# Remainders of the middle terms: a GpSimd subtraction replaced by a negated rounding and an accumulating transfer

**Profile.** How to read it: one execution, slowest core, us unless ns; L and a number is a source line. 1 busy time by engine, 2 the same in 40 slices (tenths; PEclk the granted TensorE clock), 3 DMA queues, 4 the chain that set the end, 5 groups by cost and what they waited for, 6 DMA issues and landing times.

```text
span 2120.5 us, 30622 instructions
## 1 busy us (share of the span) xinstructions
PE 1998.8 (94%) x9179; PEld 1541.2 (73%) x9179; DVE 1741.6 (82%) x3131; ACT 944.1 (45%) x2987; POOL 723.6 (34%) x1298
## 2 busy tenths in 40 slices
PE   8999996879999999999999999999999999999975
PEld 7777764557777777777777777777777777777754
DVE  5566776698888898888988888898888877889998
ACT  4554432333444444444444444444444444444432
POOL 2343322333333333333333333333333333333331
PEclk9999997999999999999999999999999999999997
DMA  5321110111122112222221222222222222111111
GB/s 164 102 90 60 53 38 23 53 53 60 61 68 68 60 61 68 68 66 63 69 67 60 60 68 68 68 68 68 62 64 62 68 75 61 53 54 60 53 45 38
DMA packets 49556, 136.33 MB, mean 64 GB/s; under 512 B 6314, under 2 KB 6388, under 8 KB 49396
## 3 DMA queue, kind: packets, MB, share of 16 engines
q1 hardware_dynamic: 49396, 134.38, 20.7%
HBM read 118.37 MB, written 15.99 MB: 63 GB/s over the span
## 4 chain that ended last, share of the span: by engine, by line
PE 67%; DVE 21%; POOL 5%; issue 4%; ACT 2%; DMA 0%; DVEq 0%; ACTq 0%; POOLq 0%; SPq 0%
PE banks L550 64%; DVE hist_all L1004 10%; DVE banks L1004 4%; DVE banks L937 2%; POOL mid_lo L1129 2%; DVE end_terms L964 1%; DVE mid_terms L957 1%; PE banks L655 1%; POOL state L1122 1%; DVE mid_terms L958 1%; POOL state L1120 1%; PE banks L600 1%; PE banks L643 1%; DVE factors L987 1%; POOL taken L1102 0%
## 5 line engine op out<-in xcount | busy, mean ns | idle before, releaser
L550 PE MATMUL banks<-end_terms,end_weight 128*128 128x378 f32 (+1 forms) x3072 | 1042.7, 489 | 2.5 <-DVE banks L937 2.3
L1129 POOL TENSOR_TENSOR mid_lo<-mid_terms,mid_hi 128x392 fp32r<-128x392 f32 x512 | 541.8, 1079 | 933.4 <-ACT mid_hi L744 870.1
L550 PEld LDWEIGHTS banks<-end_terms,end_weight 128*128 128x128 f32 x3072 | 575.7, 191 | 347.7 <-issue 10.3
L550 PE MATMUL banks<-mid_hi,w_hi 128*128 128x378 f32 (+1 forms) x1536 | 623.6, 406 | 82.0 <-POOL mid_lo L1129 54.7
L550 PE MATMUL banks<-mid_hi,w_lo 128*128 128x378 f32 (+1 forms) x1536 | 524.2, 341 | 0.0
L550 PE MATMUL banks<-mid_lo,w_hi 128*128 128x378 f32 (+1 forms) x1536 | 523.8, 341 | 0.0
L550 PEld LDWEIGHTS banks<-mid_hi,w_hi 128*128 128x128 f32 x1536 | 294.8, 192 | 135.1 <-issue 49.2
L1004 DVE SCALAR_TENSOR_TENSOR hist_all<-hist_all,factors 128x784 f32<-128x784 f32 x352 | 384.1, 1091 | 7.3
L841 ACT ACTIVATE banks<-banks,conv_bias 128x784 f32<-128x784 f32 x217 | 192.4, 887 | 391.6 <-PE banks L550 391.5
L937 DVE TENSOR_TENSOR banks<-first_product,banks 128x392 f32<-128x392 f32 x256 | 145.6, 569 | 254.8 <-PE banks L550 250.5
L1004 DVE SCALAR_TENSOR_TENSOR banks<-hist_all,factors,banks 128x784 f32<-128x784 f32 x327 | 339.1, 1037 | 6.1
(11 more groups left out here) (88 smaller groups left out, 1259.0 us busy)
## 6 DMA issues: line engine op xcount, KB each, us to landing
end_weight<-end_weights SPq DMA_DIRECT2D x256, 384.0 KB, 3.0
x_in<-in_x SPq DMA_DIRECT2D x32, 392.0 KB, 3.6
out<-hist_all SPq DMA_DIRECT2D x32, 392.0 KB, 4.1
hist_all<-in_L_conv_conv_w SPq DMA_DIRECT2D x8, 576.0 KB, 4.8
end_weights<-hist_all SPq DMA_DIRECT2D x8, 384.0 KB, 4.8
hist_all<-in_L_conv_ih_w SPq DMA_DIRECT2D x1, 48.0 KB
hist_all<-in_L_conv_hh_w SPq DMA_DIRECT2D x1, 48.0 KB
hist_all<-in_L_conv_conv_b SPq DMA_DIRECT2D x1, 4.0 KB
```

The source lines that it names most:

```text
L550: mm = nc.tensor.matmul(bank[:, o0 * HALF:o1 * HALF], w[:, 3 * (m % 2) + row, :], terms[:, m % 2, (o0 + row - 1) * HALF:(o1 + row - 1) * H ...
L1129: nc.gpsimd.tensor_tensor(mid_lo[t.n % 2][:, m, :], mid_terms[t.n % 2][:, m, :], mid_hi[t.n % 2][:, m, :].bitcast(f32), ALU.subtract).then ...
```

**Old kernel.**

| what | us |
| --- | --- |
| median of three runs | 2126.11 (2124.03 to 2128.16) |
| the profiled execution, its own time | 2122.56 |
| its span in the trace | 2120.5 |
| TensorE matmuls busy | 1998.8 (94%) |
| VectorE busy | 1741.6 (82%) |
| ScalarE busy | 944.1 (45%) |
| GpSimd busy | 723.6 (34%), of it 541.8 in the remainders |
| VectorE's share of the chain that ended last | 21%, TensorE's 67%, GpSimd's 5% |

**Computes.**

```python
for idx in range(L):                                   # L = 8
    x = relu(conv3x3(x, conv_w[idx]) + conv_b[idx])    # 128 -> 128 channels, 28 x 28
    seq = x.mean((-2, -1))
    ht, ct = dsu(seq, ht, ct, p)                       # two small linear layers, gates
    if idx != 0:                                       # hx, cx: the state of image 0
        k = k * dsu(k, hx, cx, p)[0]
        v = v * dsu(v.mean((-2, -1)), hx, cx, p)[0][..., None, None]
    q = x.mean((-2, -1))
    if k is None: k, v = q[:, None, :], x[:, None]
    else:
        w = softmax(q . k / sqrt(128))
        x = x + sum_t w_t * v_t
        k, v = append(k, q), append(v, x)
```

**Modification.** The remainder is no longer computed by GpSimd's subtraction. ScalarE rounds the middle terms twice: once as before into `mid_hi`, and once with scale -1 into `mid_lo`. GpSimd then issues one transfer from `mid_terms` to `mid_lo` within SBUF that adds while it writes, so `mid_lo` holds the terms minus their rounding; its arrival is counted by `mid_rested`. Both roundings move ahead in ScalarE's slot, from behind the gates' tanh to before the exponentials. TensorE takes all rows of the two products with `mid_hi` first, and the product with `mid_lo` last; the first of these no longer waits for the remainder. The number of history rows goes from 39 to 38, and the area for descriptors of transfers from GpSimd from 256 to 1024 bytes. `near` is the task of the next slot, `cur` that of this slot, `behind` the one two slots back.

```diff
--- before.py
+++ after.py
@@ -15,7 +15,7 @@
 GAP = 5
 LEAD_GAP = 6
 WIDE_UNTIL = 80
-HIST = 39
+HIST = 38
 SCRATCH_ROWS = 7
 LOCKSTEP = 28
 DEPTH = 3
@@ -310,8 +310,8 @@
         x_loaded = [sem(f"x_loaded{b}") for b in range(X_RING)]
         mid_formed = sem("mid_formed")
         mid_rounded = sem("mid_rounded")
-        first_rest = sem("first_rest")
-        second_rest = sem("second_rest")
+        mid_negated = sem("mid_negated")
+        mid_rested = sem("mid_rested")
         end_formed = sem("end_formed")
         edges_formed = sem("edges_formed")
         first_done = sem("first_done")
@@ -536,23 +536,27 @@
                                      identity[:, 0:min(128, PLANE - n)], start=n == 0, stop=n + 128 >= PLANE,
                                      skip_group_check=True)
 
-            def product(t, m, bank, fresh=False, rows=(1, 0, 2)):
-
-                l = t.layer
-                if m < 2:
-                    hi, lo = mid_hi[t.n % 2], mid_lo[t.n % 2]
-                    pairs = ((w_hi[l], hi), (w_lo[l], hi), (w_hi[l], lo))
-                else:
-                    pairs = ((end_weight[t.n % W_RING], end_terms[t.n % DEPTH]),)
-                for row in rows:
+            def taps(t, m, bank, w, terms, fresh=False, closes=False):
+
+                for row in (1, 0, 2):
                     o0, o1 = max(0, 1 - row), H - max(0, row - 1)
-                    for k, (w, terms) in enumerate(pairs):
-                        mm = nc.tensor.matmul(
-                            bank[:, o0 * HALF:o1 * HALF], w[:, 3 * (m % 2) + row, :],
-                            terms[:, m % 2, (o0 + row - 1) * HALF:(o1 + row - 1) * HALF],
-                            start=fresh and row == 1 and k == 0, stop=row == 2 and k == len(pairs) - 1,
-                            skip_group_check=True)
+                    mm = nc.tensor.matmul(
+                        bank[:, o0 * HALF:o1 * HALF], w[:, 3 * (m % 2) + row, :],
+                        terms[:, m % 2, (o0 + row - 1) * HALF:(o1 + row - 1) * HALF],
+                        start=fresh and row == 1, stop=closes and row == 2, skip_group_check=True)
                 return mm
+
+            def rounded_parts(t, m, fresh=False):
+                l, hi = t.layer, mid_hi[t.n % 2]
+                taps(t, m, sum_bank(t), w_hi[l], hi, fresh=fresh)
+                taps(t, m, sum_bank(t), w_lo[l], hi)
+
+            def rest_part(t, m):
+                pe.wait_ge(mid_rested, 16 * (t.number + 1))
+                return taps(t, m, sum_bank(t), w_hi[t.layer], mid_lo[t.n % 2], closes=True)
+
+            def native(t, m, bank):
+                return taps(t, m, bank, end_weight[t.n % W_RING], end_terms[t.n % DEPTH], closes=True)
 
             def begin(t):
 
@@ -560,26 +564,25 @@
                     pe.wait_ge(w_ready, 3 * (t.layer + 1))
                 wait_pair(pe, t)
                 pe.wait_ge(mid_rounded, t.number + 1)
-                pe.wait_ge(first_rest, t.number + 1)
-                product(t, 0, sum_bank(t), fresh=True, rows=(1,))
+                rounded_parts(t, 0, fresh=True)
 
             def begin_others(t):
-                product(t, 0, sum_bank(t), rows=(0, 2)).then_inc(first_done, 1)
+                rest_part(t, 0).then_inc(first_done, 1)
 
             def middle_sum(t):
                 pe.wait_ge(first_copied, t.number + 1)
-                pe.wait_ge(second_rest, t.number + 1)
-                product(t, 1, sum_bank(t)).then_inc(sum_done, 1)
+                rounded_parts(t, 1)
+                rest_part(t, 1).then_inc(sum_done, 1)
 
             def even_end(t):
                 pe.wait_ge(end_formed, t.number + 1)
                 pe.wait_ge(edges_formed, t.number + 1)
                 pe.wait_ge(seeded, t.number + 1)
                 pe.wait_ge(w_streamed[t.n % W_RING], 16 * sum(u.n % W_RING == t.n % W_RING for u in TASKS[:t.number + 1]))
-                product(t, 3, sum_bank(t))
+                native(t, 3, sum_bank(t))
 
             def odd_end(t):
-                product(t, 2, diff_bank(t)).then_inc(conv_done, 1)
+                native(t, 2, diff_bank(t)).then_inc(conv_done, 1)
 
             def side_read(slot):
 
@@ -743,6 +746,8 @@
                 act.wait_ge(mid_formed, t.number + 1)
                 nc.scalar.activation(mid_hi[t.n % 2][:, :, :], mid_terms[t.n % 2][:, :, :],
                                      ACT.Copy).then_inc(mid_rounded, 1)
+                nc.scalar.activation(mid_lo[t.n % 2][:, :, :], mid_terms[t.n % 2][:, :, :], ACT.Copy,
+                                     scale=-1.0).then_inc(mid_negated, 1)
 
             def hidden_state(m):
                 act.wait_ge(hh_mm, m + 1)
@@ -860,6 +865,8 @@
                     own_tanh("upd", lead3)
                 if quad:
                     joint_relu(quad)
+                if near is not None:
+                    round_middle(near)
                 if behind and behind.layer and slot > SCRATCH_FREE:
                     exponentials(behind)
                 if lead:
@@ -872,8 +879,6 @@
                     joint_tanh(quad)
                 if lead:
                     own_tanh("seq", lead)
-                if near is not None:
-                    round_middle(near)
                 if round_in(slot - 2) is not None:
                     round_weights(round_in(slot - 2))
                 if quad:
@@ -945,7 +950,7 @@
                 return rows[:, :, 0:W:2], rows[:, :, 1:W:2]
 
             def form_middle(t):
-                some(dve, second_rest, done_by(t.n - 2))
+                some(dve, mid_rested, 16 * done_by(t.n - 2))
                 if not t.layer:
                     wait_x(dve, t)
                 elif t.layer > 1:
@@ -1123,19 +1128,13 @@
                                                   factor[:, cols.start + l:cols.stop], ALU.mult)
                 ins.then_inc(joint_done, 1)
 
-            def rest(t, m, ready):
-
-                pool.wait_ge(mid_rounded, t.number + 1)
-                nc.gpsimd.tensor_tensor(mid_lo[t.n % 2][:, m, :], mid_terms[t.n % 2][:, m, :], mid_hi[t.n % 2][:, m, :].bitcast(f32),
-                                        ALU.subtract).then_inc(ready, 1)
-
-            def rests(t):
-
-                behind = follower(t.n - 1, 2)
-                if behind and behind.layer:
-                    pool.wait_ge(link, behind.links + 2)
-                rest(t, 0, first_rest)
-                rest(t, 1, second_rest)
+            def add_middle(t):
+
+                pool.wait_ge(mid_negated, t.number + 1)
+                some(pool, mid_rested, 16 * t.number)
+                nc.gpsimd.dma_start(mid_lo[t.n % 2][:, :, :].rearrange("p m n -> p (m n)"),
+                                    mid_terms[t.n % 2][:, :, :].rearrange("p m n -> p (m n)"),
+                                    accum_op=ALU.add).then_inc(mid_rested, 16)
 
             def step(slot):
                 quad, lead, lead3 = QUADS.get(slot), leader(slot, 2), leader(slot, 3)
@@ -1151,10 +1150,9 @@
                 if quad:
                     joint_end(quad)
                 if near is not None:
-                    rests(near)
-
-            rest(TASKS[0], 0, first_rest)
-            rest(TASKS[0], 1, second_rest)
+                    add_middle(near)
+
+            add_middle(TASKS[0])
             pool.wait_ge(consts_set, CONSTS)
             for slot in range(SLOTS):
                 step(slot)
@@ -1170,7 +1168,7 @@
     from concourse import mybir as mb
     from concourse.bass_utils import run_bass_kernel_spmd as run
 
-    nc = bacc.Bacc("TRN2", target_bir_lowering=False, num_devices=1, dynamic_dma_scratch_size=256)
+    nc = bacc.Bacc("TRN2", target_bir_lowering=False, num_devices=1, dynamic_dma_scratch_size=1024)
     arrays, args = {}, []
     for name in INPUTS:
         a = np.ascontiguousarray(inputs[name])
```

**Estimate beforehand.** The prediction took TensorE to bound the middle of the run, with VectorE fuller only in the last 220 us. It summed 2126 + 70 + 10 - 30 - 10 = 2166 us and predicted 2165 us, range 2080 to 2260 us.

**After the run.** Slower: a run takes 9.5% more time than it did.

The changed kernel takes 2327.7 us (2326.9 to 2328.2) against 2125.1 us for the kernel before, a ratio of 1.0953 with an interval of 1.0934 to 1.0972: 203 us slower. The forecast was slower, with 2165 us and a range that ended at 2260 us; the loss came out five times the forecast one. The 2327.7 us lie outside the range.

A forecast was written before the change was run, and what follows sets the result against it.

The forecast's parts named there:

- TensorE bounds the middle of the run: Middle of the run: TensorE is busy 395 of 400 us, so work taken from another engine gains nothing there.
- the transfer would take 4 us from GpSimd's turn to arrival: Remainder's transfer, issued by GpSimd and reading its destination: estimated 4 us to arrival, against about 1.2 us for the subtraction's first half.
- hidden in three slots of four and shows in the fourth: Slots without a quad: earlier rounding and a free GpSimd hide the transfer; in a quad's slot GpSimd comes only behind the gates.
- a quad loses 1.1 us more than before, 70 us in all: TensorE's wait behind a quad's gates: mean loss of 1.1 us over about 63 quads, +70 us.
- waits outside the quads go, for -30 us: TensorE's waits for the remainder outside the quads: about 30 of the 54.7 us were to go.
- The +10 us for one history row less and for later exponentials: Later exponentials of VectorE's shorter slots and one row less in the plan: together about 10 us added.
- The -10 us for an undisturbed VectorE: Tail of the run: VectorE runs undisturbed by GpSimd, saving about 10 us.

**Why the direction was right and the size was not.**

The main cause: in every fourth slot, which holds a quad (the joint gated update of up to four tasks), GpSimd works through the quad's gates before it issues the transfer of the remainder. Such a transfer took 4.6 us from issue to landing in the median, where the subtraction took 1.1 us for the half that is needed first. TensorE, which bounds the kernel, waited 144.5 us for the transfer over the run, 137.2 us of it in 56 waits right behind the gates of the 61 quads, and it ran at a lower clock after such waits. With the transfer issued before the gates instead, and everything else of the change kept, the kernel took 2113.3 us, and the kernel before, on the same chip, 2121.4 us; with the transfer behind the gates it takes 2327.7 us, beside 2125.1 us for the kernel before measured with it.

Point by point:

- That TensorE bounds the middle of the run, and that work taken off another engine gives it nothing by itself: borne out. With the transfer ahead of the gates VectorE was busy for 1645.9 us and GpSimd for 407.1 us; with the subtraction kept and the same order of matmuls they were busy for 1744.1 and 736.5 us, and that kernel was the faster one, 2099.7 against 2113.3 us.
- That the transfer would take 4 us from GpSimd's turn to arrival: right over all transfers, 3.9 us in the median, and too short where it counts, 4.6 us behind a quad's gates. The Trainium skill, "DMA: Bandwidth & Descriptors", section "Anatomy of one DMA — SWDGE (gpsimd) path", fits a transfer issued by GpSimd with 2.0 us and its bytes over 436 GB/s; an estimate from it for 392 KB is 2.9 us. The trace shows 3.9 us at the least, a microsecond more, and the trace decides.
- That it is hidden in three slots of four and shows in the fourth: borne out. All but three of TensorE's 59 waits for it stand right behind a quad's gates.
- That a quad loses 1.1 us more than before, 70 us in all: too small. The slot that the forecast worked out went from a wait of 0.8 us to 2 us by its account. A slot of this kind in the kernel after waited 2.58 us, and the mean behind the gates was 2.45 us (137.2 us over 56). And 0.8 us was no typical wait before: in the stretch from 1100 to 1500 us only 7 of 13 quads had one at all, 5.5 us together. Over the run the waits behind the gates grew from 39.7 to 137.2 us, by 97.5 us where the forecast had 70.
- That waits outside the quads go, for -30 us: this had no base. Before the change only one wait for the subtraction stood outside the quads, of 15.0 us. It stayed, as 9.7 us for the rounding and 2.7 us for the transfer. The reordering does earn something: with the subtraction kept and the rounding and the order of the matmuls changed, the kernel took 2099.7 us, 21.6 us less than before, and TensorE's wait for the remainder was 3.1 us. How much of the gain comes from the shorter waits was not shown, as with one history row less alone they fell from 54.7 to 28.8 us and the time stayed. The late transfer covered the gain up.
- The step that failed most was left out altogether, so it stood at nothing: the clock behind a wait. TensorE's granted clock stood at 1.00 before a wait of 2.58 us and at 0.50 right behind it; the three matmuls there took 1.32 us where the same three of the next slot took 0.77 us, and the twelve end matmuls took 5.00 instead of 4.02 us. Over the run the matmuls were busy for 94 us more. With TensorE kept busy by 12 needless matmuls after each quad, and the transfer just as late, the kernel took 2242.6 us, a ratio of 1.0562 to before instead of 1.0953: 81 us came back with no earlier remainder. The end matmuls took 489 ns in the mean both in that run and with the transfer ahead of the gates, 515 ns in the changed kernel, so it is not the transfers' traffic that slows them. The Trainium skill, "TensorE: Matmul & The Clock Gate", section "What's actually happening", calls the lower clock the default, which activity releases; the run with the filled wait agrees, with a mean clock of 0.979 against 0.937.
- The +10 us for one history row less and for later exponentials: the row alone gave a ratio of 0.999 (0.9975 to 1.0005), so nothing for it. VectorE's waits for the exponentials rose from 11.8 to 31.6 us, yet with the transfer moved ahead of the gates they are still there (31.8 us) and the kernel is not slower than before.
- The -10 us for an undisturbed VectorE: no run tests this by itself. VectorE's busy time fell by 92 us, and the kernel that had this relief without the late turn, at 2113.3 us, was slower than the one that kept the subtraction.

The sum from the runs: 121 us of late remainder, net of what the reordering earns, and 81 us of clock make the 202 us that the ratio of 1.0953 is worth on that chip. The forecast had 40 us for everything but the clock and nothing for the clock. The direction came out right for the reason given, the late turn in the quads' slots, though one of the gains set against it was not there.

**What to carry to other kernels.**

When a fast operation is replaced by one that is issued and lands later, look at where its issuer gets to it, not only at how long it takes. Behind a chain of small steps on one engine, all of the latency is exposed that the waiting engine has no other work for; here moving the issue ahead of the chain turned a ratio of 1.095 into one of 0.996. When a saving is forecast from a list of waits, look where they stand: one wait of 15 us made up more than a quarter of the list and did not belong to the cause. On a TensorE that is otherwise full, price a new wait twice, with the matmuls behind it at the lower clock; here 2.45 us of wait cost another 1.3 us (81 us over 61 quads). If the wait can't be removed, even repeated matmuls in its place bring the clock back, as they did here; that independent useful matmuls would do the same was not tried. And compare with the plain operation in the new order of work: the fastest kernel of all, 2099.7 us, kept the subtraction and only reordered the work around it.

**What the runs showed of the hardware.**

- TensorE's clock fell around an idle time of 2.58 us between two dense stretches: 1.00 before it, 0.50 in the 1.1 us behind it, and 1.00 again in the stretch from 1231 to 1233 us, which begins 3.5 us after the idle time. Before the change, the stretch from 1100 to 1500 us held 7 waits of at most 0.8 us in the same place, and its mean clock was 1.00.
- Repeating twelve matmuls in the place of such a wait made the kernel 81 us faster than leaving TensorE idle, at 2127.8 us of matmul time instead of 2092.8 us.
- GpSimd's subtraction slowed VectorE beside it. The 128x392 additions that form the middle terms took 684 ns in the mean before the change, 561 ns after it, and 713 ns with the subtraction put back, as the pages of these three kernels show in this order:

```profile
L957 DVE TENSOR_TENSOR mid_terms<-hist_all 128x392 f32<-128x392 f32 x224 | 153.2, 684 | 2.3 <-POOL mid_lo L1129 2.2
...
L962 DVE TENSOR_TENSOR mid_terms<-hist_all 128x392 f32<-128x392 f32 x224 | 125.6, 561 | 27.5 <-DMA mid_lo<-mid_terms 27.3
...
L960 DVE TENSOR_TENSOR mid_terms<-hist_all 128x392 f32<-128x392 f32 x224 | 159.8, 713 | 2.3 <-POOL mid_lo L1132 2.2
```

- The median of these additions was 562 ns before and 559 ns after, and the longest 1378 and 686 ns: half of them or more aren't held up, some are for long. The Trainium skill, "SBUF — State Buffer", section "SBUF: two separate sides", says that a GpSimd operation that reads SBUF and a VectorE operation with two SBUF inputs take one shared port pair in turn, each for its whole length; these numbers agree with it. Issuing the transfers (0.87 us each on GpSimd, 223 us in all) left VectorE's additions at 561 ns.
- 256 adding transfers within SBUF raised the DMA share in the stretch from 1100 to 1500 us from 0.22 to 0.44 and left the weight stream at 3.0 us from issue to landing in the median.
